# A pipelined attention step: the transposes of one tile's softmax weights put ahead of the output projection of the tile before it

**Profiler page.** The page is one execution under the profiler, slowest core; times in us unless marked ns, Lnnn a source line. Parts: engine busy times, 40 slices in busy tenths (PEclk is TensorE's granted clock), DMA queues, the critical chain, the costliest instruction groups (busy, mean ns, idle before and its releaser), DMA issues.

```text
span 413.6 us, 9988 instructions
## 1 busy us (share of the span) xinstructions
PE 355.7 (86%) x3665; PEld 289.6 (70%) x3665; DVE 302.2 (73%) x621; ACT 216.3 (52%) x448; POOL 239.7 (58%) x265
## 2 busy tenths in 40 slices
PE   0499687999999999999999967577779999999991
PEld 0345576899989999998999957445456776776760
DVE  3869767567666767666766568789998898888861
ACT  3444556453543546353544375363537687686771
POOL 0499826363535355462535476634448797897891
PEclk9999898999999999999999968868989999999997
DMA  3991000000000000000000000000000000000000
GB/s 91 362 266 28 7 8 8 8 8 4 11 5 10 6 6 6 6 0 0 0 0 0 2 0 2 0 2 0 0 1 1 2 1 25 0 16 9 0 25 25
DMA packets 11835, 9.86 MB, mean 24 GB/s; under 512 B 1401, under 2 KB 10402, under 8 KB 11810
## 3 DMA queue, kind: packets, MB, share of 16 engines
q1 hardware_dynamic: 11810, 9.53, 8.1%
HBM read 8.48 MB, written 1.05 MB: 23 GB/s over the span
## 4 chain that ended last, share of the span: by engine, by line
PE 44%; DVE 24%; POOL 14%; issue 8%; ACT 6%; DMA 1%; SPq 1%; DVEq 0%; POOLq 0%; ACTq 0%
PE psum L1001 6%; PE psum L1002 5%; PE psum L1003 5%; POOL att_a L431 5%; POOL att_a L407 4%; PE psum L1152 4%; PE psum L1174 4%; PE psum L1244 3%; DVE att_a L948 3%; PE psum L1245 3%; PE psum L1246 3%; PE psum L1266 2%; ACT att_a L546 2%; DVE cst L865 2%; PE psum L1032 2%
## 5 line engine op out<-in xcount | busy, mean ns | idle before, releaser
L458 POOL TENSOR_TENSOR parts<-att_b,parts 128x512 fp32r<-128x512 f32 x72 | 92.0, 1291 | 38.1 <-ACT parts L620 30.1
L599 ACT ACTIVATE att_a<-psum 128x512 f32<-128x512 f32 x72 | 42.9, 599 | 35.1 <-PE psum L1003 34.3
L1001 PE MATMUL psum<-parts 128*128 (+2 forms) x160 | 52.4, 328 | 4.2 <-ACT att_d L527 3.1
L961 DVE SCALAR_TENSOR_TENSOR att_b<-psum,att_a 128x512 f32<-128x512 f32 x72 | 49.4, 691 | 4.0 <-ACT att_a L599 0.9
L948 DVE TENSOR_TENSOR att_a<-psum,att_a 128x512 f32<-128x512 f32 x64 | 44.0, 688 | 11.0 <-ACT att_a L599 7.1
L620 ACT ACTIVATE parts<-att_b 128x512 fp32r<-128x512 f32 x72 | 44.9, 625 | 11.1 <-DVE att_b L961 11.1
L1002 PE MATMUL psum<-parts 128*128 (+2 forms) x160 | 49.8, 311 | 0.0
L1003 PE MATMUL psum<-parts 128*128 (+2 forms) x160 | 49.7, 310 | 0.0
L431 POOL TENSOR_TENSOR att_a<-att_a,cst 128x1024 f32<-128x1024 f32 x16 | 30.5, 1904 | 32.0 <-DVE cst L911 32.0
L400 POOL TENSOR_TENSOR lnst<-lnst,eps 128x1 f32<-128x1 f32 x16 | 3.0, 189 | 72.2 <-DVE lnst L886 72.2
L1244 PE MATMUL psum<-parts 128*128 128x512 f32 x72 | 40.1, 556 | 1.5 <-POOL parts L458 0.8
(11 more groups left out here) (203 smaller groups left out, 843.3 us busy)
## 6 DMA issues: line engine op xcount, KB each, us to landing
x_sb<-x SPq DMA_DIRECT2D x4, 256.0 KB, 6.3
ctx<-ctx SPq DMA_DIRECT2D x16, 64.0 KB, 1.8
out<-att_d SPq DMA_DIRECT2D x4, 256.0 KB, 2.3
cst<-consts SPq DMA_DIRECT2D x1, 560.0 KB, 6.6
att_a<-L_xattn_Wq SPq DMA_DIRECT2D x1, 512.0 KB
att_a<-L_xattn_Wkv SPq DMA_DIRECT2D x1, 512.0 KB
att_c<-L_xattn_Wkv SPq DMA_DIRECT2D x1, 512.0 KB, 6.6
bv_b<-L_xattn_bkv SPq DMA_DIRECT2D x1, 512.0 KB, 8.0
```

What stands on the lines that cost most here:

```text
L458: tt(in_lo[c % 3], inner_sl[c % IN_SLOTS], f32(in_hi[c % IN_SLOTS]), ALU.subtract).then_inc(pool_inlo, 1)
L599: activation(relu_sl[c % 3], bank(H_BANKS[c % 3]), ACT.Relu).then_inc(act_relu, 1)
L961: stt(inner_sl[c % IN_SLOTS], bank(H_BANKS[c % 3]), 0.0, once, ALU.max, ALU.mult).then_inc(dve_inner, 1)
L1001: mm(out, w[0], v[0], start=True, stop=False)
```

**Old kernel.**

- median of 3 runs: 414.3 us (413.36 to 414.4)
- profiled execution, its own time: 415.41 us
- its span in the trace: 413.6 us
- mean granted TensorE clock: 0.952
- busy: PE / PEld / DVE: 355.7 / 289.6 / 302.2 us (86%, 70%, 73%)
- busy: ACT / POOL: 216.3 / 239.7 us (52%, 58%)
- chain that ended last: PE 44%; DVE 24%; POOL 14%; issue 8%; ACT 6%

**Computes.**

```python
q = (query_sequence @ Wq + bq).reshape(b, tq, H, DQ)
kv = key_value_sequence @ Wkv + bkv
k = kv[..., :H * DK].reshape(b, tkv, H, DK)
v = kv[..., H * DK:].reshape(b, tkv, H, DV)
scores = jnp.einsum('bqhd,bkhd->bhqk', q, k) / jnp.sqrt(jnp.float32(DK))
...
scores = jnp.where(causal[None, None, :, :], scores, neg_inf)
attn = jax.nn.softmax(scores, axis=-1)
out = jnp.einsum('bhqk,bkhd->bqhd', attn, v).reshape(b, tq, H * DV)
return out @ Wo + bo
...
x = _layernorm(x + _L0_xattn_ref(x, ctx_1024, ...), axis=-1)
```

**Patch.** TensorE's block for tile n-2 (eight transposes of the softmax weights, with its waits) stands ahead of the block for tile n-3 (output projection, sixteen matmul instructions), where it stood behind it. Waits, semaphores, buffers and all other engines' programs stay as they were.

```diff
@@ -1141,6 +1141,14 @@
                     pe.wait_ge(dve_masked, 2 * NT)
                     pe.wait_ge(act_gate, 1)
                     logits(EARLY_TILES)
+                if t2.live:
+
+                    pe.wait_ge(pool_norm, t2.n(1, 1))
+                    if t3.live:
+                        pe.wait_ge(act_ot, t3.n(2, 2))
+                    for c in range(HP):
+                        last = tr(bank(4, 2)[:, c * P:(c + 1) * P], sm[t2.slot][:, c, :, :].rearrange("p b k -> p (b k)"), ident)
+                    last.then_inc(pe_at, 1)
                 if t3.live:
 
                     pe.wait_ge(act_ot, t3.n(2, 2))
@@ -1151,14 +1159,6 @@
                     for c in range(HP):
                         last = mm(res, ot[t3.two][:, c, :], wo_sb[:, c, :], start=c == 0, stop=c == HP - 1)
                     last.then_inc(pe_wo, 1)
-                if t2.live:
-
-                    pe.wait_ge(pool_norm, t2.n(1, 1))
-                    if t3.live:
-                        pe.wait_ge(act_ot, t3.n(2, 2))
-                    for c in range(HP):
-                        last = tr(bank(4, 2)[:, c * P:(c + 1) * P], sm[t2.slot][:, c, :, :].rearrange("p b k -> p (b k)"), ident)
-                    last.then_inc(pe_at, 1)
                 if t.live:
 
                     pe.wait_ge(act_z, (t if s % 2 == 0 else t1).n(HP // 4, HP // 2))
```

**Estimate beforehand.** The prediction took a chain through several engines, no single one, to set the attention's pace. Six even steps at 0.53 us (3.2 us) plus 0.45 us in the drain gave 3.6 us: 414.3 + 3.6 = 417.9 us, range 416.0 to 419.3.

**After the run.** New time over old: 1.0101, so slower.

The changed kernel takes 418.2 us (median of four runs, 416.88 to 418.77) against 413.8 us for the kernel before in the same comparison: a ratio of 1.0101, 95% interval 1.0071 to 1.0132, so 4.4 us slower (2.9 to 5.5 by the interval). The profiled execution of the changed kernel was the quickest of its four (416.88 us, span 415.1 us), and that of the kernel before took longer than all four executions in its median (415.41 us, span 413.6 us). The two spans therefore differ by 1.5 us only; what follows is read from steps inside the traces and not from the spans.

What follows compares the result with a forecast made beforehand.

Steps and rivals of the forecast that it cites:

- The delay of the residual: Even steps: eight transposes between value products and output projection make VectorE's residual start 0.87 us later.
- What comes back: Even steps: the second masking's 0.32 us wait for the scores disappears, leaving about 0.53 us for each even step.
- Odd steps: Attention's odd steps: the residual starts behind the sums; 1.4 us of slack covers 0.87 us, so nothing is added.
- Six pairs: Attention steps 4 to 14: six even steps in full, each costing 0.53 us, 3.2 us together.
- The drain's first step: Start of the drain: GpSimd waits for the normalisation's statistics, which come some 0.45 us later, making 3.6 us in all.
- The way to the other side: Drain's router: released by ScalarE's sigmoid, the copy coming 1.9 us earlier; time 412.4 us; chance of faster 0.05.
- The total: Whole kernel: 414.3 + 3.6 = 417.9 us, range 416.0 to 419.3; chance of slower 0.89.

**Why the prediction came true, and where its sum was off.**

**The main cause.** In the even steps the residual of one tile (VectorE) waits for its output projection (TensorE), and everything behind it hangs on it: normalisation, masking of the next scores, maximum, subtraction, exponential, and in the end TensorE's own query products two steps later. Eight transposes in front of the projection delay that residual by 0.88 us; 0.41 us comes back, and the remaining 0.47 us recur in each pair of steps (0.35 us in the first of the six): 2.71 us in all. With the new order in the even steps alone the kernel took 418.5 us, as slow as the whole change (418.2 us); with the new order in the odd steps and the drain alone it took 414.7 us beside 414.2 us, no difference that can be measured. With the transposes in front of the projection done twice, it took 424.2 us. Beside these, the medians hold some 1.4 to 1.7 us that the traced steps do not, and whose place is not shown (see the total below).

**The delay of the residual: right.** The prediction took the eight transposes at 0.87 us. From the query products that waited for ScalarE to the residual it was 5.01 us before (163.80 to 168.81) and 5.89 us after (164.86 to 170.75): 0.88 us more.

**What comes back: right in kind, 0.07 us too small.** The prediction gave back the idle time in front of the second masking, and forecast 0.53 us net. (That wait is 0.32 us, and 0.87 less 0.32 is 0.55; nothing shows where the other 0.02 us came from.) From residual to maximum it was 3.87 us before (168.81 to 172.68) and 3.46 us after (170.75 to 174.21): 0.41 us, made up of the 0.32 us and of 0.09 us because two maskings back to back take 1.28 us together instead of 0.68 and 0.69 apart. Net 0.47 us. With only four transposes moved ahead, the return covered nearly all of the delay: 0.36 us lost in six pairs, where all eight lost 2.71 us.

**Odd steps: right.** The prediction said that the odd step's residual starts behind VectorE's sums and has 1.4 us of slack to the projection. From the even maximum to the odd one it was 9.45 us before and 9.45 us after (steps 8 to 9).

**Six pairs: right, a little high.** The prediction multiplied 0.53 us by six, 3.2 us; from step 3 to step 15 the trace has 2.71 us for the change, 3.02 us for the even steps alone, and 2.75 us for the pair of kernels without the experts' steps.

**The drain's first step: wrong.** The prediction added 0.45 us, reading a wait of GpSimd for the normalisation's statistics as a wait for the projection. But the residual that these come from started with no idle time in front of it. Before, the projection ended at 235.47 and the residual started at 235.96; VectorE was still busy with the sums and values, which hang on the exponential. That is the pattern of an odd step, where the residual has slack to the projection. Rows of the kernel before:

```profile
233.44 2.03 PE L1152 MATMUL psum<-wo_sb,att_c 128*128 128x128 f32 x16
...
234.82 1.22 DVE L859 TENSOR_TENSOR v<-psum,bv_b 128x512 f32<-128x512 f32 x2
235.96 0.29 DVE L882 TENSOR_TENSOR psum<-psum,x_sb 128x128 f32<-128x128 f32 x1
```

and of the changed kernel:

```profile
235.81 1.95 PE L1160 MATMUL psum<-wo_sb,att_c 128*128 128x128 f32 x16
...
238.42 0.29 DVE L882 TENSOR_TENSOR psum<-psum,x_sb 128x128 f32<-128x128 f32 x1
```

From the maximum of step 15 to this residual it was 7.10 us in both (228.86 to 235.96, 231.32 to 238.42). The term measured 0.

**The way to the other side: it did not happen.** The prediction gave a gain a small chance: the drain's routing of the experts might be released by ScalarE's sigmoid, which follows the copy of the transposed weights and so would come 1.9 us earlier. The sigmoid did start earlier against the steps around it (at 238.34, against 238.72 in the kernel before, whose steps ran 2.46 us ahead by then). But GpSimd's addition behind it still followed the normalisation of the weights, which follows the statistics: 242.03 after, 239.56 before, 2.47 us later like everything else. From the maximum of step 15 to VectorE's first work for the experts (L948) it was 41.20 us before (228.86 to 270.06) and 41.13 us after (231.32 to 272.45): the drain as a whole neither lost nor gained.

**The total: so near only by luck.** The forecast was 417.9 us, 3.6 us above 414.3; the time was 418.2 us, 4.4 us above 413.8. The chain accounts for 2.7 to 3.0 us of the 4.4 us by the traces, and without the experts' steps the two orders stood 2.3 us apart. The chain alone would have given 414.3 + 2.7 = 417.0 us, which is in the range as well; the 0.45 us of the drain, which did not come, stood in for part of a remainder that was not forecast. This remainder is 1.4 to 1.7 us, and which part of the program holds it is not shown; the kernel before had medians of 413.8, 414.2 and 415.3 us in three comparisons, of 4, 23 and 9 runs. It may be more than scatter: set against the traced steps, the medians hold 1.7 us more with the whole change, 1.2 us with the even steps alone and 1.9 us with the doubled transposes, but 0.5 us or less with four transposes moved, with the odd steps and the drain alone, and without the experts' steps. The traced executions themselves show no such order: outside the stretch from step 3 to step 15 they took between 271.9 and 275.4 us, the kernel before 274.9 us and the changed one 273.7 us. One stretch that varies enough between executions is the first group of the experts, from VectorE's first work for the experts to its sum for the next group (L932). In the six full traces it took between 47.96 and 50.45 us, with no relation to the order of the work (50.08 before, 49.14 after, 50.45 with the even steps alone, 47.96 with the doubled transposes). The second and third groups took 29.4 us each in all six. Whether the change lengthens that stretch in more executions was not tested; the lower end of the interval, 2.9 us, needs almost none of it. In the two traces the first group is also why the spans differ by 1.5 us and not by 2.7: it was 0.94 us shorter in the changed kernel's, and the time up to step 3 was 0.25 us shorter.

**Why TensorE's own gain was worth nothing.** The earlier transposes let ScalarE copy them earlier, and the two halves of the scores run closer: 2.09 us instead of 2.33 in the even step, 2.08 instead of 2.38 in the odd one, 0.54 us a pair. Rows of the kernel before:

```profile
169.47 2.33 PE L1174 MATMUL psum<-ctxt,att_d 128*64 128x64 f32 x64
...
177.99 2.38 PE L1174 MATMUL psum<-ctxt,att_d 128*64 128x64 f32 x64
```

and of the changed kernel:

```profile
170.53 2.09 PE L1174 MATMUL psum<-ctxt,att_d 128*64 128x64 f32 x64
...
178.81 2.08 PE L1174 MATMUL psum<-ctxt,att_d 128*64 128x64 f32 x64
```

TensorE hands all of it back at the next query products, where it waits 1.36 us instead of 0.33: the 1.03 us more are the 0.54 us gained and the 0.47 us lost, to 0.02 us. A busy share hides this. The next rows give a stretch from step 3 to the drain: its bounds and length, the busy time of TensorE's matmul side, its weight loads, VectorE, ScalarE and GpSimd, then the granted clock, the DMA share and rate; first before, then after:

```profile
88.10:234.00 145.90, 143.73 (x2289) 133.98 (x2286) 97.68 (x171) 68.24 (x150) 68.28 (x76) 1.00 0.02 4
```

```profile
88.10:234.00 145.90, 139.87 (x2242) 130.85 (x2239) 95.85 (x170) 66.30 (x149) 67.02 (x75) 1.00 0.02 4
```

TensorE is 98.5% busy before (143.73 of 145.90 us), VectorE 67%, GpSimd 47%; yet what set the pace was a chain through all of them, and moving TensorE's work about, none added, cost time. The two limits stood close together, though: TensorE waited only 0.33 us a pair for this chain, so by an estimate from that row a shorter chain with this order could not have given back more than that before TensorE's own work set the pace. The Trainium skill, in "Perfetto Trace Analysis", section "Identifying the Most-Contended Engine", says that matmul busy time is not a good measure of how close TensorE is to its peak. No run here measures that peak; what this trace shows is that 98.5% busy did not keep a change of order alone from costing time.

**What to carry to other kernels.**

In a software pipeline that goes round through several engines, look for the first consumer that stands idle for an instruction before putting anything in front of that instruction: here VectorE idled 1.20 us for the projection in even steps and not at all in odd ones, and the same swap cost 0.47 us in the first and nothing in the second. Price the delay against the next wait down the chain, which gives back a fixed part and no more: here four transposes in front cost 0.06 us a pair in the mean of six pairs, eight 0.45 us, and sixteen 1.35 us. In the written-out first and last steps read the row of the consumer itself (has it an idle time, and whose?) and not that of an engine further down, which inherits the wait.

**What the runs showed of the hardware.**

A transpose has a mean duration of 272 ns in the rows, but eight in a row move the chain by 0.87 us, 0.109 us each. (The ends of matmuls in these rows are modelled by the profile.) The group in the stretch from 98 to 228 us, and its piece of the chain, in the changed kernel:

```profile
L1150 PE MATMUL psum<-cst,att_a 128*128 128x128 f32 x88 | 11.4, 272 | 0.0
```

```profile
167.94 0.87 PE psum L1150 x8
```

The Trainium skill, in "TensorE: Matmul & The Clock Gate", section "Part 4: PE-mode transpose", gives about 275 ns for one of 128x128 in a kernel, beside about 390 ns in isolation, measured in bf16. The trace agrees with the first as a duration (272 ns, here in f32), while for a sum of back-to-back transposes the 0.109 us of the chain is what counts.

Executions of the kernel before differed by 3.2 us in one comparison (412.38 to 415.57) and by 3.7 us in another (413.3 to 417.01), and the traces differ in places that the change does not touch. One is the granted clock of TensorE ahead of the loop. From 60 to 76 us it was 0.89 in the trace before, partly at the lower of its two levels, and 1.00, all at the upper one (2.4 GHz), in the trace after; from the maximum of step 1 to that of step 2 it took 13.38 us and 12.08 us. All eight traces fall in these two kinds, whatever the order of the work: 13.38 to 13.58 us in the four with 0.89, 12.08 us in the four with 1.00. From 68 to 72 us, where the clock had fallen in the trace before, TensorE was busy for 2.30 us there and for 1.74 us in the trace after, where it had not. Another is single small instructions of VectorE. The same one on 128x4 values took 1.02 us in the first group of the experts before, and 0.17 us after:

```profile
298.63 1.02 DVE L832 TENSOR_SCALAR r<-r 128x4 f32<-128x4 f32 x1
```

```profile
301.03 0.17 DVE L832 TENSOR_SCALAR r<-r 128x4 f32<-128x4 f32 x1
```

What makes it long was not looked into, and it does not by itself set the time of that group: with the new order in the even steps alone it took 0.17 us too, in the longest first group of the six (50.45 us). For a change worth 0.5 us a pair, the steps inside one trace were steadier than the span: from step 3 to step 15 two traces of the order before gave 140.47 us both times, and two of the changed order 143.18 and 143.22 us.
